# A graph layer with experts: five of the 49 destination blocks summed by accumulating gathers

### Which function is being tuned?

```python
# x: 6250 x 256 f32; 200000 edges src -> dst, sorted by dst; every node also has an edge to itself
xn = layernorm(x)
deg = number of edges into a node, its own included;  dinv = deg ** -0.5
gnn = prelu(segment_sum((xn @ W)[src] * (dinv[src] * dinv[dst])[:, None], dst) + b)
mix = linear attention of 4 heads over all nodes, then W_out and b_out
x = x + gnn + mix
x = x + ffn(layernorm(x))      # 8 experts of width 512, the best two of each node, softmax weights
```

### What was edited?

The last five blocks (44 to 48) get no matrix. The scaled rows are also stored to DRAM (`hs_rows`) in the list stage, from a ring of five buffers. GpSimd sums each row's 64 list entries with 64 indirect DMAs for each block (320 in all), the first of which writes and the others of which add to an SBUF tile; each waits until the one before it on the same tile has landed. Nine are issued in each step of the other 44 blocks, ahead of the scatters of that step. The gathered blocks are finished beside blocks 36, 38, 40, 41 and 42, so that five steps finish two blocks. The filler rows of the experts' regions are stored after the last step (one tile for each expert), not after block 45.

```diff
+GATHERED = 5
+DENSE = BLOCKS - GATHERED
+GATHER_AFTER = (36, 38, 40, 41, 42)
+PER_STEP = 9
+HS_RING = 5
...
                 def rest(b):
                     n = b % SEVENTH
-                    dve.wait_ge(s_hi, b + 1)
+                    hs = hs_buf[:, b % HS_RING, :]
+                    dve.wait_ge(s_hs, b + 1)
+                    dve.tensor_copy(parts[:, b, 0, :], hs).then_inc(s_hi, 1)
                     if b % 2 == 1:
                         wait(dve, s_low_even, (b - SEVENTH) // 2 + 1)
-                    dve.scalar_tensor_tensor(out=rest_buf[:, n, :], in0=x_all[:, b, :], scalar=dinv[:, b:b + 1],
-                                             in1=parts[:, b, 0, :], op0=ALU.mult, op1=ALU.subtract
-                                             ).then_inc(s_rest, 1)
+                    dve.wait_ge(s_hi, b + 1)
+                    dve.tensor_tensor(rest_buf[:, n, :], hs, parts[:, b, 0, :], ALU.subtract).then_inc(s_rest, 1)
...
+                def store_rows(b):
+                    sp.wait_ge(s_hs, b + 1)
+                    sp.dma_start(hs_rows[b * P:(b + 1) * P, :], hs_buf[:, b % HS_RING, :]
+                                 ).then_inc(s_tab[b % HS_RING], 16)
...
                 def first_part(b):
                     act.wait_ge(s_kept, b + 1)
-                    wait(act, s_rest, b if b >= 6 * SEVENTH else b - 1)
-                    act.activation(parts[:, b, 0, :], x_all[:, b, :], ACT.Copy, scale=dinv[:, b:b + 1]
-                                   ).then_inc(s_hi, 1)
+                    wait(act, s_rest, b - HS_RING + 1)
+                    wait(act, s_tab[b % HS_RING], 16 * (b // HS_RING))
+                    act.activation(hs_buf[:, b % HS_RING, :], x_all[:, b, :], ACT.Copy, scale=dinv[:, b:b + 1]
+                                   ).then_inc(s_hs, 1)
...
         def blocks_sync(sp):
...
-                if isinstance(b, int) and b == FILL_AT:
-                    sp.wait_ge(s_fillat, 1)
-                    for e in range(EXPERTS):
-                        to = sp.value_load(fill_i[0:1, e:e + 1], min_val=0, max_val=EXPERTS * REGION - FILL_ROWS)
-                        sp.dma_start(x_rows[bass.ds(to, FILL_ROWS), :].rearrange("(a p) n -> p a n", p=P),
-                                     filler.unsqueeze(1).to_broadcast([P, FILL_ROWS // P, ROW])
-                                     ).then_inc(s_filled, 16)
...
         def blocks_gpsimd(pool):
+            def add_rows(n):
+                k, j = n // GATHERED, n % GATHERED
+                slot = MAX_DEG if k == 0 else k - 1
+                if k > 0:
+                    pool.wait_ge(s_acc[j], 16 * k)
+                    passed(pool)
+                pool.indirect_dma_start(
+                    out=acc[:, j, :], in_=hs_rows[:, :], out_offset=None,
+                    in_offset=bass.IndirectOffsetOnAxis(ap=glist[:, j, slot:slot + 1], axis=0),
+                    bounds_check=PADDED - 1, oob_is_err=False,
+                    compute_op=ALU.bypass if k == 0 else ALU.add).then_inc(s_acc[j], 16)
...
+            added = 0
+            for s in range(BLOCKS + 1):
+                if multiplies(s):
+                    for n in range(added, min(added + PER_STEP, GATHERED * SLOTS)):
+                        add_rows(n)
+                    added += PER_STEP
+                for e, re in finished_in(s, s % 2):
+                    scatter(e, re)
...
             def residual(b, r):
                 n = b * RES_OPS
-                x1 = x_ld[:, r, :]
+                x1, sums = x_ld[:, r, :], ps_am[r][:, 0:D]
                 dve.wait_ge(s_ah, b + 1)
                 dve.wait_ge(s_ld[r], (b - r) * 16 + 32)
-                dve.scalar_tensor_tensor(out=t1, in0=ps_am[r][:, 0:D], scalar=dinv[:, bass.ds(b, 1)],
+                if gathers(b):
+                    sums = acc[:, SEQ[b] - DENSE, :]
+                    dve.wait_ge(s_acc[SEQ[b] - DENSE], 16 * SLOTS)
+                    passed(dve)
+                dve.scalar_tensor_tensor(out=t1, in0=sums, scalar=dinv[:, bass.ds(block_of(b), 1)],
                                          in1=bgnn_bc[:], op0=ALU.mult, op1=ALU.add).then_inc(s_res, 1)
...
             def body(s, r):      # VectorE
...
+                if len(ends) == 2:
+                    first, second = ends
+                    residual(*first)
+                    unit(d + 1, 4)
+                    normal(*first)
+                    unit(d + 1, 5)
+                    residual(*second)
+                    choose(*first)
+                    normal(*second)
+                    unit(d + 1, 6)
+                    slots(*first)
+                    unit(d + 1, 7)
+                    unit(d + 2, 0)
+                    choose(*second)
+                    unit(d + 2, 1)
+                    slots(*second)
+                    for u in range(2, 4):
+                        unit(d + 2, u)
+                    return
...
             def body(s, r):      # TensorE
...
+                if gathers(s):
+                    mixed(s, r).then_inc(s_ah, 1)
+                    return
+                ends = finished_in(s, r)
...
+                for i in range(BLOCKS):
+                    for j in range(PARTS):
+                        last = pe.matmul(ps_am[r][:, 0:D], adj[:, rd, i, :], parts[:, i, j, :],
+                                         start=(i == 0 and j == 0), stop=(i == BLOCKS - 1 and j == PARTS - 1),
+                                         skip_group_check=True)
+                    if isinstance(s, int) and s == BLOCKS - 1 and i in LAST_USE:
+                        last.then_inc(s_used, 1)
+                    if is_dense(d + 1) and i % 3 == 2 and i // 3 < BANKS:
+                        build(d + 1, 1 - rd, i // 3)
...
+        def fill(eng, n):
+            to = eng.value_load(per_i[0:1, 2, n:n + 1], min_val=0, max_val=EXPERTS * REGION - P)
+            eng.dma_start(x_rows[bass.ds(to, P), :], filled).then_inc(s_filled, 16)
+
         def experts_sync(sp):
             sp.wait_ge(s_fill, 3 + 16 * (SPARE // P))
+            sp.wait_ge(s_plan, 1)
+            for n in range(EXPERTS // 2):
+                fill(sp, n)
```

More of the change, by code:

```diff
@@ L742, in gps_layer @@
         s_rest = sem("s_rest")
+        s_hs = sem("s_hs")
+        s_tab = [sem(f"s_tab{n}") for n in range(HS_RING)]
+        s_glist = sem("s_glist")
         s_mid = sem("s_mid")
@@ L925, in _ @@
                 split_lists(6)
+                gather_rows()
                 keep_lists(6)
@@ L947, in _ @@
             def _(sp):
-                for b in range(SPLIT - 1, BLOCKS):
-                    spill(sp, s_spilled, b, b % 4)
+                def store_rows(b):
+                    sp.wait_ge(s_hs, b + 1)
+                    sp.dma_start(hs_rows[b * P:(b + 1) * P, :], hs_buf[:, b % HS_RING, :]
+                                 ).then_inc(s_tab[b % HS_RING], 16)
+                for c in range(7):
+                    for n in range(SEVENTH):
+                        if n < PROJECT[c]:
+                            b = FIRST_OF[c] + n
+                            spill(sp, s_spilled, b - 1, (b - 1) % 4)
+                            if b == BLOCKS - 1:
+                                spill(sp, s_spilled, b, b % 4)
+                        store_rows(c * SEVENTH + n)
+                for n in range(HS_RING):
+                    sp.wait_ge(s_tab[n], 16 * len(range(n, BLOCKS, HS_RING)))
                 for r in range(2):
@@ L1017, in _ @@
                 pe.wait_ge(s_totalt, 1)
-                pe.matmul(ps_ptr[:, 0:BLOCKS], before_p, deg[:], start=True, stop=False)
-                pe.matmul(ps_ptr[:, 0:BLOCKS], total_t, before[0:BLOCKS, 0:BLOCKS], start=False, stop=True)
+                for which, lo, hi in ((before_p, 0, DENSE), (before[:], DENSE, BLOCKS)):
+                    pe.matmul(ps_ptr[:, lo:hi], which, deg[:, lo:hi], start=True, stop=False)
+                    pe.matmul(ps_ptr[:, lo:hi], total_t, before[0:BLOCKS, lo:hi], start=False, stop=True)
                 pe.matmul(ps_ptr[:, NODE_PAIRS:NODE_PAIRS + BLOCKS], ident_p, deg[:], start=True,
@@ L1027, in stack @@
                     for j in range(2):
-                        for n in range(SEVENTH):
+                        for n in range(min(SEVENTH, DENSE - c * SEVENTH)):
                             for h in range(2):
@@ L1097, in _ @@
                             "(t e) -> e t", e=P), allow_slow_non_contiguous=True).then_inc(g_idx, 16)
+                    sp.wait_ge(g_add, ALL_GROUPS * BLOCKS)
+                    with sp.Fori(0, BLOCKS) as b:
+                        sp.dma_start(hs_rows[bass.ds(b * P, P), :], row(x_all[:, bass.ds(b, 1), :])
+                                     ).then_inc(g_rows, 16)
+                    sp.wait_ge(g_rows, BLOCKS * 16)
             @block.gpsimd
@@ L1191, in gps_layer @@
         s_put = [sem(f"s_put{r}") for r in range(2)]
+        s_acc = [sem(f"s_acc{j}") for j in range(GATHERED)]
         ps_ring = [psum[0], psum[1], psum[2], psum[7]]
@@ L1200, in gps_layer @@
```

(174 more changed lines are left out.)

78 lines of the change are left out of this document (50 added, 28 removed).

### Where does the old version spend its time?

How to read it: one execution, slowest core, us unless ns; L and a number is a source line. 1 busy time by engine, 2 the same in 40 slices (tenths; PEclk the granted TensorE clock), 3 DMA queues, 4 the chain that set the end, 5 groups by cost and what they waited for, 6 DMA issues and landing times.

```text
span 1722.3 us, 46098 instructions
## 1 busy us (share of the span) xinstructions
PE 1587.5 (92%) x14953; PEld 1419.4 (82%) x14954; DVE 1072.4 (62%) x2979; ACT 692.9 (40%) x1736; POOL 389.3 (23%) x358
## 2 busy tenths in 40 slices
PE   5997329999999999999999999999985999999996
PEld 3786318888888888888888888888875999999996
DVE  6673976666666666666666666666633454545453
ACT  3545624333333344333333333333412444444442
POOL 3213750111111111111111111111011444444443
PEclk9998658999999999999999999999997999999998
DMA  8111004100011010100000000001272444444441
GB/s 249 46 40 59 19 23 147 32 31 31 31 34 34 31 34 31 35 32 31 31 31 31 31 31 31 31 34 34 60 216 46 72 69 71 71 66 68 70 73 26
DMA packets 84807, 92.85 MB, mean 54 GB/s; under 512 B 11413, under 2 KB 78098, under 8 KB 84614
## 3 DMA queue, kind: packets, MB, share of 16 engines
q1 hardware_dynamic: 60966, 59.43, 12.0%
q0 software_dynamic: 23792, 32.82, 9.8%
HBM read 47.32 MB, written 46.63 MB: 55 GB/s over the span
## 4 chain that ended last, share of the span: by engine, by line
PE 79%; DMA 3%; DVE 1%; SPq 1%; issue 1%; POOL 0%; POOLq 0%; ACT 0%; DVEq 0%
PE psum_all L1471 45%; PE psum_all L1707 10%; PE psum_all L1716 10%; PE psum_all L1428 8%; PE psum_all L1439 3%; DMA out<-kv_region 2%; PE psum_all L1696 1%; PE psum_all L1454 1%; PE psum_all L1447 1%; PE psum_all L1440 1%; DMA out<-io 1%; DVE kv_region L1319 1%; SPq L1242 0%; DMA x_rows<-wk,slot_i 0%; DMA io<-xnt 0%
## 5 line engine op out<-in xcount | busy, mean ns | idle before, releaser
L1471 PE MATMUL psum_all<-r_region,kv_region 128*128 128x256 bf16 x7203 | 914.3, 272 | 0.0
L1471 PEld LDWEIGHTS psum_all<-r_region,kv_region 128*128 128x128 bf16 x7203 | 662.9, 98 | 71.8 <-issue 0.4
L1283 ACT CAST kv_region<-psum_all 128x490 bf16<-128x490 f32 (+1 forms) x637 | 357.7, 563 | 621.1 <-PE psum_all L1428 620.9
L1271 POOL DMA_INDIRECT x_rows<-wk,slot_i x98 | 122.3, 1248 | 925.0 <-DVE slot_i L1393 860.9
L1319 DVE TENSOR_TENSOR kv_region<-iota_lo,lists 128x1024 bf16<-128x1024 bf16 x392 | 270.2, 689 | 20.1 <-PE psum_all L1428 7.0
L1428 PE MATMUL psum_all<-kv_region 128*128 128x98 bf16 x3136 | 250.6, 209 | 8.4 <-DVE kv_region L1319 8.0
L1428 PEld LDWEIGHTS psum_all<-kv_region 128*128 128x128 bf16 x3136 | 212.2, 98 | 24.2 <-DVE kv_region L1319 10.0
L1577 POOL DMA_INDIRECT out<-kv_region x105 | 164.9, 1570 | 246.5 <-DMA out<-kv_region 173.3
L1319 DVE TENSOR_TENSOR kv_region<-iota_key,lists 128x784 bf16<-128x784 bf16 x392 | 219.3, 560 | 0.0
L1707 PE MATMUL psum_all<-kv_region 128*128 128x128 f32 x1680 | 206.9, 277 | 0.0
L1716 PE MATMUL psum_all<-r_region,kv_region 128*128 x840 | 198.5, 379 | 0.0
(11 more groups left out here) (244 smaller groups left out, 1318.2 us busy)
## 6 DMA issues: line engine op xcount, KB each, us to landing
kv_region<-x_rows SPq DMA_DIRECT2D x105, 129.0 KB, 2.1
io<-xnt SPq DMA_DIRECT2D x49, 128.0 KB, 2.1
r_region<-in_x SPq DMA_DIRECT2D x12, 512.0 KB, 4.6
io<-in_x SPq DMA_DIRECT2D x48, 128.0 KB, 2.1
out<-io SPq DMA_DIRECT2D x48, 128.0 KB, 1.7
xnt<-io POOLq DMA_DIRECT2D x42, 128.0 KB, 2.0
x_rows<-kv_region SPq DMA_DIRECT2D x8, 645.0 KB, 7.9
g_region<-in_L_ffn_W SPq DMA_DIRECT2D x8, 512.0 KB, 8.9
```

Source lines behind the costliest of these rows:

```text
L1271: pool.indirect_dma_start(out=x_rows[:, :], in_=x_row[0:n, rb, c, :], in_offset=None, out_offset=bass.IndirectOffsetOnAxis(ap=slot_i[0:n, ...
L1283: act.copy(adj[:, r, :, k * BANK_COLS:k * BANK_COLS + n], ring[:, 0:BLOCKS * BANK_COLS].rearrange("p (i q) -> p i q", q=BANK_COLS)[:, :, 0 ...
L1471: last = pe.matmul(ps_am[r][:, 0:D], adj[:, r, i, :], parts[:, i, j, :], start=(i == 0 and j == 0), stop=(i == BLOCKS - 1 and j == PARTS - 1),
```

### How long did it take before?

| | before |
|---|---|
| median of 3 runs (lowest to highest) | 1723.94 us (1722.68 to 1724.01) |
| the profiled execution, its own time | 1723.85 us |
| its span | 1722.3 us |
| TensorE busy / VectorE / ScalarE / GpSimd | 92% / 62% / 40% / 23% |
| granted TensorE clock, mean | 0.958 |
| 600 to 900 us (steps): TensorE / VectorE / ScalarE / GpSimd busy | 300.00 / 204.81 / 118.82 / 35.72 us |
| 600 to 900 us: granted clock, DMA share | 1.00, 0.10 |
| chain that ended last: TensorE's share | 79%, of which the products (L1471) 45% |
| first and last build step begins | about 265 and 1270 us |

### What did the forecast say?

TensorE was taken to bound the steps: 1724 - 93 (five steps) - 5 (last step's stall) + 8 (list stage) + 5 (five steps finishing two blocks) = 1639 us, with a range from 1618 to 1685.

### Did it help?

Run time went down by 5.1%.

| | before | after |
|---|---|---|
| median, us (runs) | 1723.97 (4) | 1636.12 (4) |
| lowest to highest | 1722.68 to 1724.26 | 1634.92 to 1637.84 |
| ratio after to before | | 0.9493, 95% interval 0.9476 to 0.9509 |
| span of the profiled execution | 1722.3 | 1634.9 |
| granted clock, mean | 0.958 | 0.953 |

The page of the kernel after: header, busy times, and the groups that answer to the products and to the earlier trace rows.

A forecast was written before the change was run, and what follows sets the result against it.

The forecast's parts named there:

- The steps: TensorE-bound steps: five of 20.82 us go, each gathered block keeping about 2.2 us on TensorE; 93 us less.
- the crowding of VectorE: Five steps finishing two blocks: VectorE's 14.2 us grow by about 4 us, with more waits; 1 us each, 5 us added.
- The list stage: VectorE sets its length; per block a 570 ns instruction becomes cast (300 ns) and subtraction (436 ns); about 8 us added.
- The filler stores: Moving them away from the late x loads removes the last step's stall of 4.6 us; 5 us less in the sum.
- the new stores hide behind the last scatter: After the last rank: the moved filler stores should hide behind the last scatter, which lands 6.8 us after issue.
- GpSimd keeps up: Nine gathers and two scatters make 16.6 us in a 20.8 us step; landing waits hidden, issue plus landing at most 7.5 us.
- The rival that I named: Gathers landing slowly, 14 us each: GpSimd lags 6.9 us in 36 steps, 248 us, about 1887 us; slower given chance 0.07.

### Why was the prediction right, and which of its terms were not?

The measured outcome is 1723.97 to 1636.12 us, 87.9 us less. The forecast was 1639 us, 85 less. That the two are 3 us apart is in part luck. The steps came out 5.2 us better than forecast (93.2 us gained, not 88), and the list stage with the first step 5.2 us worse (13.2 us lost, not 8).

**Main cause.** TensorE set the length of the destination steps and still does; five of them are gone. A step is 20.82 us before and after the change. With three blocks gathered instead of five the kernel took 1673.2 us, 37.1 us more, so 18.5 us for each block. The gathers that replaced the products are free: with 315 of the 320 left out the kernel took 1635.7 us, 0.4 us less, and the stretch of its trace in which the gathered blocks are finished was as long, 156.7 us.

**The steps: forecast 93 us less and 5 back, measured 93.2 net.** Five steps are 104.1 us. I charged 2.2 us for what a gathered block keeps on TensorE and 1 us for the crowding of VectorE, 3.2 in all; the chain shows 2.7 us for each of the four that lie ahead of the last step. Of this 2.0 us are its own work on TensorE (the rows of its products in the trace before add up to 1.7). The crowding is there, but as one definite wait: TensorE comes back for a PSUM tile 1.0 us before VectorE has read it, three times. The steps with two finished blocks don't otherwise run into VectorE.

**The list stage: forecast +8 us, measured +12.4, and +0.8 in the first step. This is the term that missed.** Of the 12.4 us, 1.3 lie ahead of the stage; from the instruction that makes `ptr_i` to the first one-hot instruction it took 106.0 us before and 117.1 after, 11.1 more. Two errors partly cancel in this term. The first is the price. I priced the cast at 300 ns and the subtraction at 436; the rows after are 420 and 526 ns, so that the sum should have been 49 x 0.376, 18 us:

```profile
L850 DVE TENSOR_TENSOR g_region<-g_region,r_region 128x256 f32<-128x256 f32 x49 | 25.8, 526 | 3.2
L846 DVE CAST r_region<-g_region 128x256 bf16<-128x256 f32 x49 | 20.6, 420 | 12.8 <-ACT g_region L1018 12.8
...
L854 DVE TENSOR_TENSOR r_region<-g_region,r_region 128x256 bf16<-128x256 f32 x24 | 11.9, 496 | 0.0
```

Half of the casts take under 0.29 us and the longest 1.30, so the mean lies well above the usual instance. The subtraction's 436 ns was itself a mean from this stage before the change, and its own shape rose too, from 436 to 496 ns. What makes the long instances was not found.

The second error is the path. I took VectorE to set the stage's length, from one window in which it was busy 9.52 of 10 us. It is that full only from 170 to 230 us; over the whole stage before (140 us to the first one-hot instruction) it is busy 80.9 of 115.4 us. After the change it is busy 96.6 of 127.8 us: 15.7 us more work made the stage 12.4 us longer. And with the first part made by ScalarE again, which took a pass of 20 us off VectorE, the kernel took 1634.7 us, no better: VectorE then waited longer for ScalarE, 22.9 us in place of 12.8. The stores to DRAM are not the cause either: without them the kernel took 1635.5 us and the stage was no shorter. What stays is that one more pass over each block costs the stage about 11 us with either of the two engines making it. That this comes from each waiting for the other is the likely reading of these waits, and it isn't shown by a run. Whether sharing the pass between them would give the time back was not tried.

**The filler stores: forecast 5 us, measured 4.9 by the stages, 6.8 by the medians.** Moving them alone, in the kernel before, gave 6.8 us (1716.9 against 1723.7). In its trace 1.6 us of the difference lie ahead of the first step, where nothing was changed. The reason was right: the sync queue issued the filler stores ahead of the x rows of the last block, whose step began 4.6 us late. I left out the clock: behind that stall TensorE had a granted clock of 0.50 from 1269 to 1274 us, and 1.00 there with the stores moved, which made the last step 17.9 us long in place of 20.3. Against these 7.0 us, 2.1 us were lost behind the last products. I had also said that the new stores hide behind the last scatter. They don't: after the change the chain of waits ends its step stage with them.

```profile
1218.29 4.09 DMA x_rows<-kv_region
```

Little was lost by it, since before the change it was the last scatter that landed there, in 6.78 us: from the end of the last products to the experts' first are 23.3 us before and 21.5 after.

**GpSimd keeps up: right, but by luck in the size.** I counted 9 x 1.57 + 2 x 1.25 = 16.6 us in a step of 20.8. The true sum is 20.4 us in a step of the trace after: a gather takes 1.61 us in the mean and 0.30 us lies ahead of each indirect DMA, which is not in the busy column. The row for the accumulating scatters that I priced from hid it, as most of their idle time (173.3 of 246.5 us) was put down to landings. But the timeline before has it between the two scatters of a step:

```profile
349.20 1.38 POOL L1271 DMA_INDIRECT x_rows<-wk,slot_i  x1 [0.30 <-issue]
```

With eleven gathers a step GpSimd needed about 24.4 us, the steps from 507 to 946 us came to 24.4 us in the mean and the kernel took 1709.6 us. The rival that I named, GpSimd falling behind and holding up the steps, is therefore real and was 0.4 us away, but by the cost of issue and not by slow landing. From its start on GpSimd to its landing a gather takes 3.6 to 4.0 us in the chain of the run with eleven gathers a step, of which one is shown. The kernel after waited for a landing only 15 times, 5.9 us in all.

```profile
505.34 3.87 DMA kv_region<-hs_rows,glist
```

The Trainium skill, in Perfetto Trace Analysis, section "Summary: the profiler window per engine type", says that the interval shown for a DMA issued by GpSimd ends with its descriptors and hides the movement of the data. By that rule the 1.56 us of a gather is GpSimd's own time and not the transfer; the trace agrees, with 1.56 us on GpSimd against 3.6 to 4.0 us from its start to landing in the run with eleven gathers a step.

### What carries over to other kernels?

Where one engine is full and another nearly idle, work that moves between them gains the full price on the first, here 18.5 us for each block, until the second is full; find that point first, and count the time between instructions, 0.30 us for each of GpSimd's indirect DMAs, as well as the instructions. Where the filling work shares a queue with work that must not be late (here two scatters for each step), too much of it makes that work late: two more gathers in a step cost 73 us. In a stage where two engines hand each block back and forth, a full window of one of them doesn't make it the limit of the whole stage. Look at its busy time over the whole stage, and price an added instruction by means with a margin: the casts' mean was 420 ns and their median 288. Moving the added pass to the other engine did not shorten this stage.

### What did the runs show of the hardware?

- A gather by GpSimd costs the same when few of its rows are in bounds. The DMA share falls from 0.47 to 0.22 and 0.12 as the lists run out, while a gather still takes 1.55 us at the very end of the 320 (the median of all is 1.56):

```profile
1015.49 1.55 POOL L1344 DMA_INDIRECT kv_region<-hs_rows,glist  x1 [0.30 <-issue]
1017.34 1.55 POOL L1344 DMA_INDIRECT kv_region<-hs_rows,glist  x1 [0.30 <-issue]
```

- TensorE held 20.82 us a step and granted clock 1.00 while the DMA share rose from about 0.10 to 0.47.
- At the end of a block of the program VectorE's drain came 3.8 us after its last instruction before the change and in the run with the first part on ScalarE, but 1.5 us after it in the kernel after. What makes the difference was not found; in the run with the first part on ScalarE it swallowed a gain of 2.4 us.
